# Gated stage on limited rows, local attention with half of its heads in one exponential, all engines reordered

### What is the reference?

```python
# gated attention: 8 heads of 16, per batch, lower triangular in (query s, key t)
log_D = where(ltr, lfm, -inf) + ig;  m = max(log_D, -1);  D = exp(log_D - m)
C = (qk + k_hop) * D                      # k_hop: q times an embedding row per (s, t)
h = (C / (max(|sum(C, -1)|, exp(-m)) + EPS)) @ v;  h = layer_norm(h per head)
x = x + h
# six layers; 16 heads of 64, windows of 32 with one window back
for i in range(6):
    q, k, v = split(shift_tokens(x) @ Wqkv[i]);  q, k = rotary(l2norm(q) * qs), rotary(l2norm(k) * ks)
    sim = where(mask, -big, q @ k.T * 8.0)
    x = x + (softmax(sim) @ v) @ Wo[i]
    xn = layer_norm(shift_tokens(x))
    a, gate = split(xn @ W1[i] + b1[i]);  x = x + (a * gelu(gate)) @ W2[i] + b2[i]
```

### Which lines change?

Gated stage: round k uses only the keys that can count, 32, 64, 96 or 128 of them (`c_rows`), and `c_ct` is cleared ahead by GpSimd. The outputs are made transposed, with the 32 columns of the values as weights, on four column groups of the array, copied and transposed back. Local stage: the score mask is a matmul over 64 rows per parity of heads (before 128); for the odd heads, queries are scaled by their norms on GpSimd (`scale_queries`), VectorE subtracts the maxima, one exponential of 512 columns replaces eight, and VectorE sums. The output is now made by 64 matmuls of 64 columns with the probabilities as weights (before 48 of 64 or 32 columns with the values as weights), copied, transposed by 8 transposes, and copied again. The order of pieces changes on PE, DVE, ACT and POOL.

```diff
+        def c_rows(k):
+            return WINDOW * (k // 4 + 1)
 # POOL
+            pool.memset(flat(c_ct), 0.0).then_inc(sem("ct_cleared"), 1)
+            def scale_queries(n):
+                    pool.tensor_tensor(q, q, r, ALU.mult).then_inc(sem("keys"), 1)
 # ACT
+            for n in (0, 2):
+                act.wait_ge(sem("c_ht_ps"), n + 1)
+                copy(c_ot[:, n, :], f32v(n)).then_inc(sem("c_ot_act"), 1)
...
+            def exp_all(n):
+                if unit(n):
+                    act.wait_ge(sem("reduced"), n + 1)
+                    act.activation(flat(d_p[:, 1]), flat(d_p[:, 1]), ACT.Exp, scale=QK_SCALE).then_inc(sem("p"), 1)
 # DVE
+            def less_maxima(n):
...
+                dve.tensor_tensor(d_p[:, 1], bank3(pair(n) + 1, DH // 2), mx8[:, 1, :].unsqueeze(2).broadcast_to([P, DH // 2, KW]),
+                                  ALU.subtract).then_inc(sem("reduced"), 1)
+            def row_sums(n):
...
+                    dve.reduce_sum(sums8[:, 1, :], d_p[:, 1], AX.X).then_inc(sem("summed"), 1)
 # PE, gated stage
-                    mm(out[:, v * BH:(v + 1) * BH], c_pe[:, k * SG + v, :], q_all[...
+                    mm(out[:, v * BH:(v + 1) * BH], c_pe[:, k * SG + v, 0:m], q_all[...
...
-                    o = ((b % 2) * CH + h) * CA
-                    i = mm(bank[b // 2][:, o:o + CD + 1], c_ct[:, b * CH + h, :], c_va[:, b, h, 0:CD + 1])
+                    o, q = (2 * (b % 2) + h // 4) * S, h % 4
+                    i = mm(bank[b // 2][q * CA:(q + 1) * CA, o:o + S], c_va[:, b, h, :], c_ct[:, b * CH + h, :])
...
+            for n in range(4):
+                pe.wait_ge(sem("c_ot_dve" if n % 2 else "c_ot_act"), n // 2 + 1)
+                for i in range(4):
+                    t = transpose(bank[4 + n][:, i * S:(i + 1) * S], c_ot[:, n, i * S:(i + 1) * S])
 # PE, local stage: scores
                 for r in range(2):
-                    mm(f32v(pair(n) + r), ident16[:, :], band16[:, :].unsqueeze(1).broadcast_to([P, DH // 2, KW]),
+                    rows_ = slice(DD * r, DD * (r + 1))
+                    mm(f32v(pair(n) + r), query16[rows_, :], band16[rows_, :].unsqueeze(1).broadcast_to([DD, DH // 2, KW]),
 # attend
-                        for q0, q1 in ((0, 64), (64, 96), (96, 128)):
+                        for w in range(S // WINDOW):
+                            q = slice(w * WINDOW, (w + 1) * WINDOW)
...
-                                m = mm(bank[pair(n) + r][rows_, i * S + q0:i * S + q1], value, d_pt[rows_, r, i, q0:q1])
+                                m = mm(bank[pair(n) + e][q, cols], d_pt[rows_, r, i, q], value)
+            def output_transposed(n, e):
+                pe.wait_ge(sem(f"o_out{e}"), n + 1)
+                for i in range(4):
+                    m = transpose(bank[pair(n) + e][:, i * S:(i + 1) * S], d_o[:, e, i * S:(i + 1) * S])
```

More of the change, by code:

```diff
@@ L54 @@
 UNITS = L * B
[L55 to L59, removed]
+MEAN_BANK, VAR_BANK, OUT_BANK = 0, 2, 6
+GATE_BANKS, VALUE_BANKS = (3, 4, 7), (7, 1, 2)
+QUERIES = ((0, 2 * WINDOW), (2 * WINDOW, 3 * WINDOW), (3 * WINDOW, 4 * WINDOW))
+ORDERS = {"proj": (0, 1, 2, 3, 4, 5), "qkt_ps": (0, 1, 2, 3), "sq": (0, 1, 2, 3), "rotated": (0, 1, 2, 3), "ss": (0, 1, 2, 3), "rot_sum": (0, 1, 3, 2),
+          "keys": (0, 2, 3), "ot_ps": (0, 1), "mx": (0, 1), "nb": (0,), "p": (1, 0), "rsum": (1, 0),
+          "p_scaled": (1, 0), "pt_ps": (1, 0), "w1_ps": (0, 2, 1, 3, 4, 5), "gelu": (0, 2, 1), "gated": (0, 1, 2), "qkt_act": (0, 1, 2, 3)}
 MASKED = 1e30
@@ L82, in shape_constants @@
     i = np.arange(P)
-    own, row_, key = i[:, None] // WINDOW, i[:, None] % WINDOW, np.arange(WINDOW)[None, :]
+    row_, key, first = i[:, None] % WINDOW, np.arange(WINDOW)[None, :], i[:, None] % (P // 2) < WINDOW
     before, same = np.where(key >= row_, 0.0, -MASKED), np.where(key <= row_, 0.0, -MASKED)
-    band = np.where(own == 0, np.concatenate([same, np.full((P, WINDOW), -MASKED)], 1), np.concatenate([before, same], 1))
+    band = np.where(first, np.concatenate([same, np.full((P, WINDOW), -MASKED)], 1), np.concatenate([before, same], 1))
+    q, k = i[None, :], i[:, None] % (P // 2)
+    query = np.where(q < WINDOW, k == q, k == WINDOW + q % WINDOW)
     causal = np.where(i[:, None] > i[None, :], -MASKED, 0.0)
@@ L124, in program @@
         band16 = sb("band16", [P, KW], BF16)
+        query16 = sb("query16", [P, P], BF16)
         ctx_all = sb("ctx_all", [P, B, S])
@@ L179, in program @@
         d_pt, _ = carve(ar2, half2 + 4 * 4 * S, 2, 4, S)
+        d_o, _ = carve(ar2, half2 + 4 * 4 * S + 2 * 4 * S, 2, N)
         d_gl, o1 = carve(ar2, o1, FC, N)
@@ L236, in program @@
         c_w1 = sb("c_w1", [P, 1])
+        c_ot, _ = carve(ar3, 0, 4, N)
         c_h, _ = carve(ar1, 0, BH, CD)
@@ L494, in rotate @@
                     pool.tensor_tensor(d_qk[:, c, :], d_t1[:, c, :], d_t2[:, c, :], ALU.add).then_inc(sem("rot_sum"), 1)
+            def scale_queries(n):
+                if unit(n):
+                    pool.wait_ge(sem("rn"), n + 1)
+                    for c in range(2):
+                        pool.wait_ge(sem("rot_sum"), nth("rot_sum", n, c))
+                    q = flat(d_qk[:, 0:2]).rearrange("p (h r d) -> p h r d", r=2, d=DD)[:, :, 1, :]
+                    r = of_parity(d_rn[n % 2][:, 0:DH], 1).unsqueeze(2).broadcast_to([P, DH // 2, DD])
+                    pool.tensor_tensor(q, q, r, ALU.mult).then_inc(sem("keys"), 1)
             def scale_keys(n, c):
@@ L520, in _ @@
             pool.wait_ge(sem("xn"), LN_D + 1)
-            for u in range(-3, UNITS + 7):
+            for u in range(-2, UNITS + 7):
                 j = u % G
+                if j == 2:
+                    stage_x(u + 1, ("keys", u, 0), ("p_scaled", u - 2, 0))
+                rotate(u, 3)
+                if j == 3:
+                    stage_x(u + 1, ("rot_sum", u, 3), ("keys", u, 0), ("p_scaled", u - 2, 0))
+                rotate(u, 2)
+                if j == 3:
+                    stage_x(u + 2, ("rot_sum", u, 2))
+                scale_keys(u, 2)
+                scale_keys(u, 3)
+                rotate(u + 1, 0)
                 scale_probs(u - 1, 1)
-                if j == 1:
-                    stage_x(u + 2, ("p_scaled", u - 1, 1), ("rot_sum", u + 1, 0), ("p_scaled", u - 1, 0))
+                if j == 0:
+                    stage_x(u + 2, ("p_scaled", u - 1, 1), ("rot_sum", u + 1, 0), ("keys", u, 3), ("keys", u, 2))
                 rotate(u + 1, 1)
[L527 to L539, removed]
+                ffn_shift(u - 2, ("rot_sum", u + 1, 1), ("p_scaled", u - 1, 1), ("rot_sum", u + 1, 0), ("keys", u, 3))
+                scale_probs(u - 1, 0)
+                scale_queries(u + 1)
         @block.scalar
@@ L567, in _ @@
             act.wait_ge(sem("consts_loaded"), 48)
-            for dst, src in ((ident16, ident), (band16, band)):
+            for dst, src in ((ident16, ident), (band16, band), (query16, query)):
                 copy(dst[:, :], src).then_inc(sem("masks16"), 1)
@@ L716, in pt_out, with o_out @@
                     copy(flat(d_pt[:, r]), f32v(pair(n) + r)).then_inc(sem(f"pt{r}"), 1)
+            def o_out(n, e):
+                if unit(n):
+                    act.wait_ge(sem("o_ps"), n + 1)
+                    copy(d_o[:, e, :], f32v(pair(n) + e)).then_inc(sem(f"o_out{e}"), 1)
             def ot_out(n, r):
                 if unit(n):
-                    act.wait_ge(sem("ot_ps"), 2 * n + r + 1)
+                    act.wait_ge(sem("ot_ps"), nth("ot_ps", n, r))
                     copy(flat(d_ot[:, r]), f32v(pair(n) + r)).then_inc(sem("ot"), 1)
@@ L764, in gelu @@
                    .then_inc(sem("gelu"), 1)
-            for u in range(-3, UNITS + 7):
+            for u in range(-2, UNITS + 7):
                 hl, j = u // G, u % G
-                qkt_out(u + 1, 1)
+                exps(u - 1, 0, 2, 4)
+                exps(u - 1, 0, 4, 6)
+                exps(u - 1, 0, 6, 8)
+                norms(u + 1)
+                v_out(u + 1, 1)
+                if j == 1:
+                    normed_square(hl - 1)
                 pt_out(u - 1, 1)
-                norms(u + 1)
-                exps(u, 0, 0, 2)
                 if j == 1:
                     normed_guess(hl - 1)
[L774 to L784, removed]
+                pt_out(u - 1, 0)
+                qkt_out(u + 1, 0)
+                qkt_out(u + 1, 1)
+                exps(u, 0, 0, 2)
+                exp_all(u)
+                o_out(u - 1, 0)
                 if j == 1:
                     table(hl - 1, GELU_TABLES)
-                v_out(u + 2, 1)
+                squares(u + 2, 0)
+                squares(u + 2, 1)
+                if j == 1:
+                    gelu(hl - 1, 0)
+                qkt_out(u + 1, 2)
+                ot_out(u - 1, 0)
+                if j == 1:
+                    gelu(hl - 1, 2)
+                qkt_out(u + 1, 3)
+                ot_out(u - 1, 1)
                 if j == 1:
                     gelu(hl - 1, 1)
```

(138 more changed lines are left out.)

42 lines of the change are left out of this document (23 added, 19 removed).

### Where does the old version spend its time?

One profiled execution on the slowest core, in us unless ns is written; L12 is line 12 of the kernel. 1 busy time (PEld: TensorE's weight loads), 2 busy tenths in 40 slices (PEclk: granted clock), 3 DMA queues, 4 the chain that ended last, 5 costly groups with the idle time before them and its releaser, 6 DMA issues.

```text
span 1292.1 us, 38783 instructions
## 1 busy us (share of the span) xinstructions
PE 1206.8 (93%) x15691; PEld 859.2 (66%) x15691; DVE 952.7 (74%) x1840; ACT 801.2 (62%) x2699; POOL 645.2 (50%) x738
## 2 busy tenths in 40 slices
PE   5998799979996899999999999999999999999975
PEld 2776567768992577676767676766766676667662
DVE  5664543345517899898989898989989898989832
ACT  3664122175303678687877787787878777768752
POOL 4777770000003566565646465656656564646620
PEclk7897799999957899999999999999999999999986
DMA  4222121003030111131103111121113110111100
GB/s 141 59 57 52 52 84 32 17 1 99 34 130 16 35 36 35 36 100 49 37 19 100 51 36 34 42 85 43 35 35 101 46 40 18 51 51 36 35 2 16
DMA packets 40117, 63.86 MB, mean 49 GB/s; under 512 B 6774, under 2 KB 21116, under 8 KB 39180
## 3 DMA queue, kind: packets, MB, share of 16 engines
q1 hardware_dynamic: 35820, 53.03, 14.4%
q0 software_dynamic: 4128, 8.46, 2.5%
HBM read 35.75 MB, written 0.56 MB: 28 GB/s over the span
## 4 chain that ended last, share of the span: by engine, by line
PE 81%; DVE 10%; ACT 4%; issue 3%; POOL 1%; DMA 0%; SPq 0%; DVEq 0%; POOLq 0%; ACTq 0%
PE bank L1246 71%; PE bank L1249 10%; ACT ar L544 1%; DVE ar L1076 1%; ACT ar L636 1%; DVE ar L1079 1%; DVE d_n L1102 1%; DVE ln_t L812 1%; DVE ar L848 1%; DVE ln_t L810 1%; DVE d_ss L1086 1%; ACT ar L705 1%; DVE mx L1118 1%; DMA row<-rows 0%; POOL ar L494 0%
## 5 line engine op out<-in xcount | busy, mean ns | idle before, releaser
L1246 PE MATMUL bank<-ar 64*32 64x64 f32 (+7 forms) x12856 | 579.4, 237 | 18.8 <-DVE ar L1176 5.0
L1246 PEld LDWEIGHTS bank<-ar 64*32 64x32 f32 (+3 forms) x12856 | 473.5, 131 | 179.4 <-issue 163.6
L739 ACT ACTIVATE ar<-bank,nb,d_rq 128x64 f32<-128x64 f32 x768 | 308.6, 443 | 5.1 <-DVE nb L1124 4.0
L494 POOL TENSOR_TENSOR ar<-ar 128x512 f32<-128x512 f32 x192 | 244.1, 1274 | 132.7 <-DVE ar L1079 129.3
L544 ACT ACTIVATE ar<-bank 128x512 f32<-128x512 f32 (+1 forms) x330 | 188.9, 603 | 181.6 <-PE bank L1249 170.8
L1246 PE MATMUL bank<-ar,d_xs 128*128 128x512 f32 x576 | 289.1, 616 | 8.7 <-issue 4.2
L1249 PE MATMUL bank<-con,ar 128*128 128x128 f32 x1432 | 203.4, 288 | 21.8 <-POOL ar L503 7.6
L1249 PEld LDWEIGHTS bank<-con,ar 128*128 128x128 f32 x1432 | 172.5, 148 | 66.0 <-issue 33.4
L739 ACT ACTIVATION_READ_ACCUMULATOR ar<-bank,nb,d_rq 128x1 f32 x768 | 187.2, 244 | 0.0
L1246 PEld LDWEIGHTS bank<-ar,d_xs 128*128 128x128 f32 x576 | 98.9, 193 | 92.1 <-issue 66.6
L1086 DVE TENSOR_REDUCE d_ss<-ar 128x8 f32<-128x512 f32 x192 | 130.5, 680 | 24.1 <-ACT ar L705 23.6
(11 more groups left out here) (170 smaller groups left out, 1131.9 us busy)
## 6 DMA issues: line engine op xcount, KB each, us to landing
ar<-ar SPq DMA_DIRECT2D x192, 128.0 KB
ar<-w_qkv SPq DMA_DIRECT2D x6, 1536.0 KB, 7.0
ar<-e_w SPq DMA_DIRECT2D x16, 256.0 KB, 3.1
ar<-maxima_ SPq DMA_DIRECT2D x8, 512.0 KB, 4.1
ar<-w_o SPq DMA_DIRECT2D x6, 512.0 KB, 4.2
ar<-rpe,idx POOLq DMA_INDIRECT x128
ar<-w SPq DMA_DIRECT2D x6, 341.0 KB
ar<-w SPq DMA_DIRECT2D x6, 128.0 KB
```

Of the source, the lines that this page charges most:

```text
L494: pool.tensor_tensor(d_qk[:, c, :], d_t1[:, c, :], d_t2[:, c, :], ALU.add).then_inc(sem("rot_sum"), 1)
L739: e = act.activation(d_p[:, r, p, :], bank[pair(n) + r][:, p * KW:(p + 1) * KW], ACT.Exp, bias=nb8[:, r, p:p + 1], scale=d_rq[n % 2][:, 2 ...
L1246: return pe.matmul(dst, lhs_t, rhs, start=start, stop=stop, **kw)
```

### How long did it take before?

| | |
|---|---|
| time, median of 3 runs | 1291.4 us (1285.58 to 1294.16) |
| the profiled execution | 1294.09 us, span 1292.1 us, mean granted clock 0.944 |
| busy over the span | PE 1206.8 (93%), PEld 859.2 (66%), DVE 952.7 (74%), ACT 801.2 (62%), POOL 645.2 (50%) |
| the 60 us from 900 (local stage) | PE 59.55, DVE 53.31, ACT 46.87, POOL 35.65, clock 1.00 |
| the 40 us from 360 (end of the gated stage) | PE 33.74, DVE 10.47, ACT 6.40, clock 0.57 |
| chain that ended last | PE 81%, DVE 10%, ACT 4%, issue 3% |

### Did it help?

Slower: a run takes 5.2% more time than it did.

| | before | after |
|---|---|---|
| time, median | 1290.69 us (4 runs, 1285.58 to 1294.16) | 1357.11 us (4 runs, 1349.52 to 1363.27) |
| ratio to before | | 1.0515, 95% interval 1.0451 to 1.0580: slower |
| the profiled execution | span 1292.1 us, clock 0.944 | 1356.64 us, span 1354.6 us, clock 0.934 |
| busy | PE 1206.8 (93%), DVE 952.7, ACT 801.2, POOL 645.2 | PE 1175.2 (87%), DVE 946.4, ACT 791.4, POOL 689.8 |
| PE records | 15691 | 17627 |

TensorE has less busy time than before, and yet the kernel takes 66 us more. "issue", time in which an engine waited for nothing that the profile shows, grew from 3% to 8% of the chain.

What follows compares the result with a forecast made beforehand. The prediction took TensorE to bound both changed stages. From 1291 us it subtracted 11 (gated rounds), 15 (gated outputs) and 14 (local stage) to reach 1251 us, range 1220 to 1282.

Steps and rivals of the forecast that it cites:

- Where the bound lies: Gated rounds and local stage: TensorE bounds both, busy for 38.84 of 40 us in the rounds and nearly all the local stage.
- Rounds of the gated stage: Gated rounds: fewer weight columns save 1.3, 1.0 and 0.5 us in each round of 32, 64 and 96 keys, 11 us.
- The step that the weights set the pace: Gated rounds: at 112 ns per 64-column record, the weight load sets the time, so fewer weight columns shorten it.
- VectorE's 2.2 us as a floor: Gated rounds: VectorE's 1.8 us of busy time a round, about 2.2 us with its waits, becomes the new floor.
- Outputs of the gated stage: Gated outputs: 128 records fall from 26.02 to 7 us; with copy, transposes and a normalization chain counted, 15 us saved.
- Both mechanisms: Gated outputs: small weights on four column groups overlap as the scores do; 2 us of a normalization chain was hidden.
- Work of the local stage: Local stage, TensorE per unit: output matmuls minus 1.4 us, masks minus 0.3, eight more transposes plus 1.0; net 0.7 us less.
- The wait of the scores for the last value copy: Local stage: only four transposes separate last value projection and next scores, so about 0.4 us per unit is given back.
- 0.3 us times 48 units gives 14 us: Local stage: net gain per unit, after the new wait, times the units, 14 us saved.
- the replacement of 2.99 us of attention matmuls by 1.55 us of them: Local stage, per unit: output matmuls fall from 2.99 us to about the scores' 1.55, minus 1.4 us.
- The way to a slower kernel that I named: Local stage: longer odd-head chain and carried-over even-head exponentials make TensorE wait 1 us more per unit, about 1305 us; slower 0.07.

### Why was the prediction wrong?

The forecast was 1251 us, faster; the kernel takes 1357.1 us against 1290.7. The main cause is the supply of instructions to TensorE. The changed local stage puts masks, 64 score matmuls, 12 transposes and 64 attention matmuls behind one another: some 540 instructions (weight loads counted) in 4.7 us. They arrive in blocks of 256, and TensorE stood still for the next block up to 3.4 us at a time: 77 us of stops in ten FFN periods (40 of the 48 units), against 1 us before. 40 us of them follow blocks that ran in under 3 us, after which TensorE nearly always stopped, and 30 us follow blocks of over 4 us whose successor came late. With the 64 attention matmuls replaced by two wide ones of about the same total time, in the same place and behind the same waits, 8 instructions instead of 256 per unit (they compute something else, so this is a test and no remedy), the kernel took 1259.7 us: 97 us less, where the local stage's change costs 98. Doubling the score matmuls in the old order, with nothing else of the local stage's change, brought 88 us of the same stops and 189 us of time for 72 us of work.

- Where the bound lies: right only in part. TensorE does set the pace, but "busy" was taken for what its time consists of. Small matmuls that overlap on parts of the array cost 12 ns a record, and each record is two instructions; there the supply is the bound, not the array.
- Rounds of the gated stage, 11 us expected: 17.1 us came (57.33 to 40.20 us). The step that the weights set the pace was right down to 64 keys and not below: a round took 3.6 us with 128 keys, 2.7 with 96, 1.9 with 64 and 1.8 with 32. TensorE reached this pace although I took VectorE's 2.2 us as a floor. VectorE was busy for 19.55 of 20 us there, fell behind, and caught up in the later, longer rounds, since four banks lie between the two.
- Outputs of the gated stage, 15 us expected: the matmuls fell from 26.02 to 3.70 us instead of 7. Part of that is the clock, which I had not counted: granted at 0.53 over the 26.02 us and at 1.00 over the 3.70; with the gated stage's change alone the same matmuls took 5.13 us at 0.71. From their start to the first transpose of the normalized result it is 29.7 us before (360.04 to 389.76) and 10.3 us after (337.75 to 348.01), 19.5 us less. Both mechanisms were right and undersized; with the gated stage's change alone the kernel took 1258.75 us, 33 us less than before (1291.96 us beside it), where I had 26.
- Work of the local stage, 0.7 us less per unit: right as work. The 64 attention matmuls take 1.5 us where nothing stops them (982.86 us into the kernel with them moved behind two projections, 1.48 us for all 128 records), the masks 0.39 us instead of 0.59.
- The wait of the scores for the last value copy, 0.4 us per unit: right, 0.34 us in a typical unit, 12.3 us in 40 units.
- The step that failed is the sum "0.3 us times 48 units gives 14 us" gained: the replacement of 2.99 us of attention matmuls by 1.55 us of them was priced by the scores' time alone. The scores' time was taken from an order in which few blocks are made of nothing but fast instructions. The local stage lost 98 us instead. Even with the wide matmuls it gained nothing: 1259.7 us against 1258.8 with the local stage unchanged, as 24 us of stops and 17 us of waits for ScalarE stayed.
- The way to a slower kernel that I named, a longer softmax chain with 1305 us, was the wrong one too (and 1 us in each of 48 units on top of 1251 is 1299, not 1305). Such waits exist: with the attention output moved behind two projections the stops halved, but waits for ScalarE and VectorE came up and the kernel took 1391.9 us; with the attention output made as before, 1339.5 us. They are a second limit, not the first.

The 95.6 us that ten periods cost more add up, as an estimate: 77 us of stops, 12 us of waits for the value copy, up to 32 us by the granted clock (0.96 instead of 1.00 over 797.5 us), less 28 us of saved work (0.7 us in 40 units), 93 us. The clock is a consequence: granted at half, 1.2 of 2.4 GHz, for 65 us of these periods and never in those of the kernel before. After a stop of 3.35 us it stood at 0.50, and four records of 512 columns took 3.78 us, against 1.98 us elsewhere; with the stops mostly gone only 7 us at half were left.

Open: why some packets start late, which makes the 30 us of stops behind blocks of over 4 us, and why 24 us of stops stay with the wide attention output (18 us at ends of blocks; 7 us elsewhere, 0.66 us at a time). The packet that TensorE stood waiting for at 1006.55 us started at 1007.59, 4 us after the block ahead of it was entered, while the next layer's weights were being loaded; whether other transfers delay it was not tried. And whether the new form of the attention output would pay in the old order, with sparse work between it and the scores, was not tried either.

### What carries over to other kernels?

Count TensorE's instructions as well as its time: a float32 matmul is four, and a run of several hundred at 6 ns each outran the blocks of 256 in which they came. Before small overlapping matmuls are gathered, look for "issue" waits inside a group, at equal distances in instructions; wide matmuls put between the dense groups halved such waits here and still lost time to others, while fewer, wider matmuls removed most of them. To test it, replace the small matmuls by wide ones of the same time in the same place: anything else moves waits too, as two runs here did. And measure each stage's change alone: the gated stage's was worth 33 us, which the other one hid.

### What did the runs show of the hardware?

- A block's supply has a latency: in the kernel after, the shortest times from entering a block to the first instruction of the next, where TensorE stopped, were 3.2 to 3.3 us; often they were over 4. With the scores doubled, eight of 59 were shorter, 1.7 to 2.8 us. At the stops of over 0.6 us at ends of blocks, TensorE went on 1.2 to 1.6 us after a packet of instructions had landed (144 stops in five kernels).
- Matmuls with 32 weight columns on four column groups of the array overlap: 128 records of 128 columns took 3.70 us, 29 ns each, at a granted clock of 1.00, against 56 ns for records of only 64 columns on one column group (0.89 us for 16, below). The 203 ns of the 128 records of 17 columns with 128 weight columns (26.02 us) can't be set beside this, as the granted clock was 0.53 there. The Trainium skill (TensorEngine Tiling (Array Packing), section Tiling Modes) has four tiles of 128 x 32 for such weights, and the trace agrees that they run side by side.
- Weight columns set the pace of narrow matmuls only above a point. In the timeline of the kernel with the gated stage's change alone, the starts of neighbouring groups of 16 records of 64 columns are 0.89 us apart with 32 weight columns, 0.93 with 64, 1.36 with 96 and 1.79 with 128:

```profile
299.63 1.06 PE L1262 MATMUL bank<-ar,ctx_all 128*32 128x64 f32 x16
300.52 1.06 PE L1262 MATMUL bank<-ar 128*32 128x64 f32 x16
...
307.89 1.10 PE L1262 MATMUL bank<-ar 128*64 128x64 f32 x16
308.82 1.10 PE L1262 MATMUL bank<-ar,ctx_all 128*64 128x64 f32 x16
...
317.71 1.52 PE L1262 MATMUL bank<-ar,ctx_all 128*96 128x64 f32 x16
319.07 1.52 PE L1262 MATMUL bank<-ar 128*96 128x64 f32 x16
...
328.08 1.95 PE L1262 MATMUL bank<-ar 128*128 128x64 f32 x16
329.87 1.95 PE L1262 MATMUL bank<-ar,ctx_all 128*128 128x64 f32 x16
```
